# Three of eight key tiles of a softmax denominator summed by VectorE, the rest by GpSimd

### What does this kernel compute?

```python
xn = _layernorm(x)
c_q = xn @ W_DQ + b_DQ;  c_kv = xn @ W_DKV + b_DKV
q = concat([c_q @ W_UQ + b_UQ, c_q @ W_QR + b_QR])      # per head
k = concat([c_kv @ W_UK + b_UK, xn @ W_KR + b_KR])      # per head
attn = softmax(q @ k.T * scale, axis=-1)                # 4 x 8 x 1024 x 1024
o = attn @ (c_kv @ W_UV + b_UV)
x = x + o @ W_O + b_O + moe(xn)                         # 8 experts, top 2, exact gelu
```

### Which lines change?

In blocks 8 to 14 VectorE sums key tiles 0, 1 and 2 of the even units (heads 0 and 1) with one strided reduce, cut in four parts of 256 columns by three tiles: two in slot 5, one each in slots 6 and 7. GpSimd adds the other five key tiles to that sum, and all eight of the odd units, in the order 3, 5, 7, 6, 8, 9 to 15: twelve additions in a block, as before. No key tile is left over, so TensorE makes four products instead of eight. They move from the end of slot 3 to slot 5, between the context products and the maxima, and the biases take slot 3. In every second one of these blocks the sums live in `w1_t` and `w2_t`, so that GpSimd need not wait for the products of the block just before.

```diff
+SUMMED = 3
@@ aux_in_slot
+    if s in (3, 5) and is_late(b - 1):
+        use = ("bias", b + 1, 0) if s == 3 else ("sums", b - 1, 0)
@@ added
-    return ADDED if b < EXPERTS_AT // BLOCK else ADDED + 1
+    return KT if is_late(b) else ADDED
+
+def is_late(b):
+    return EXPERTS_AT // BLOCK <= b < NBLOCKS - 1
+
+def first_added(u):
+    return SUMMED if is_late(u // BLOCK) and u % 2 == 0 else 1
+
+ADD_ORDER = [u ^ 1 if u % BLOCK // 2 == SUMMED else u for u in range(UNITS)]
@@ buffers
+        def sums_place(b, pair):
+            if b % 2 == 1 or not is_late(b):
+                return psum[:, pair, :]
+            return [w1_t, w2_t][pair][:, :, :].rearrange("p a b -> p (a b)")[:, 0:2 * QC]
@@ GpSimd, add_probs
                 if kt == 1:
-                    if u >= BLOCK:
-                        pool.wait_ge(sums_ready, u // BLOCK)
+                    if b > 0:
+                        pool.wait_ge(sums_ready, b - 1 if is_late(b) else b)
                     before = probs[:, (u - 2) % PROBS, :]
                 else:
-                    pool.wait_ge(pool_added, ADDS[u - 2])
-                    before = psum[:, pair, :]
+                    if kt == first_added(u):
+                        pool.wait_ge(three_summed, sums_by(b))
+                    else:
+                        pool.wait_ge(pool_added, ADDS[u - 2])
+                    before = place
@@ ScalarE, exponentials (the ring of probs)
-                    if old % BLOCK // 2 < added(old // BLOCK):
+                    if old % BLOCK // 2 < SUMMED and first_added(old) == SUMMED:
+                        act.wait_ge(three_summed, sums_by(old // BLOCK))
+                    elif old % BLOCK // 2 < added(old // BLOCK):
@@ VectorE
+            def sum_three(b, part):
+                if part == 0:
+                    dve.wait_ge(probs_ready, b * BLOCK + 2 * SUMMED - 1)
+                    dve.wait_ge(sums_ready, max(b - 1, 1))
+                here = slice(part * QC // 2, (part + 1) * QC // 2)
+                dve.reduce_sum(sums_place(b, 0)[:, here], probs[:, 0:2 * SUMMED - 1:2, here].rearrange("p k n -> p n k"),
+                               AX.X).then_inc(three_summed, 1)
@@ VectorE, slot, behind the maxima of the slot
+                for part in {5: (0, 1), 6: (2,), 7: (3,)}.get(s, ()) if is_late(b) else ():
+                    sum_three(b, part)
@@ TensorE, slot
                 if u % 4 == 1 and u > 4 and u != EXPERTS_AT + 1:
                     add_contexts(u - 2)
+                joined = u % 4 == 1 and aux_in_slot(u) and aux_in_slot(u)[0] == "sums"
+                if joined:
+                    fill(aux_in_slot(u))
                 if u + LEAD < UNITS and u % 4 == 1 and u != EXPERTS_AT + 1:
                     maxima(u + LEAD)
@@
-                if aux_in_slot(u):
+                if aux_in_slot(u) and not joined:
                     fill(aux_in_slot(u))
```

More of the change, by code:

```diff
@@ L104, in added, with sums_by @@
         return ADDED - 2
-    return ADDED if b < EXPERTS_AT // BLOCK else ADDED + 1
-def is_added(u):
-    return 1 <= u % BLOCK // 2 < added(u // BLOCK)
-ADDS = [sum(is_added(v) for v in range(u + 1)) for u in range(UNITS)]
+    return KT if is_late(b) else ADDED
[3 more added lines that the diff above has]
+    return SUMMED if is_late(u // BLOCK) and u % 2 == 0 else 1
+def is_added(u):
+    return first_added(u) <= u % BLOCK // 2 < added(u // BLOCK)
+def sums_by(b):
+    return sum(is_late(c) for c in range(b + 1)) * 4
+ADD_ORDER = [u ^ 1 if u % BLOCK // 2 == SUMMED else u for u in range(UNITS)]
+ADDS = [sum(is_added(v) for v in ADD_ORDER[:ADD_ORDER.index(u) + 1]) for u in range(UNITS)]
+BLOCK_ADDS = [max(ADDS[b * BLOCK:(b + 1) * BLOCK]) for b in range(NBLOCKS)]
 FETCH_AT = {EXPERTS_AT + 2: (2, 0), EXPERTS_AT + 6: (3, 0), EXPERTS_AT + 14: (2, 1), EXPERTS_AT + 18: (3, 1),
@@ L289, in moe_transformer_layer @@
         pool_added = sem("pool_added")
+        three_summed = sem("three_summed")
         sums_ready = sem("sums_ready")
@@ L392, in in_block @@
             def in_block(b):
-                if b > 0:
+                if b > 0 and not is_late(b - 1):
                     move_sums(b - 1)
@@ L396, in in_block @@
                     move_bias(b + 1)
+                if is_late(b - 1):
+                    move_sums(b - 1)
                 if b > 0:
@@ L475, in add_probs @@
                 pool.wait_ge(probs_ready, u + 1)
-                kt, pair = u % BLOCK // 2, u % 2
+                b, kt, place = u // BLOCK, u % BLOCK // 2, sums_place(u // BLOCK, u % 2)
                 if kt == 1:
-                    if u >= BLOCK:
-                        pool.wait_ge(sums_ready, u // BLOCK)
+                    if b > 0:
+                        pool.wait_ge(sums_ready, b - 1 if is_late(b) else b)
                     before = probs[:, (u - 2) % PROBS, :]
                 else:
-                    pool.wait_ge(pool_added, ADDS[u - 2])
-                    before = psum[:, pair, :]
-                pool.tensor_tensor(psum[:, pair, :], before, probs[:, u % PROBS, :], ALU.add).then_inc(pool_added, 1)
+                    if kt == first_added(u):
[3 more added lines that the diff above has]
+                    before = place
+                pool.tensor_tensor(place, before, probs[:, u % PROBS, :], ALU.add).then_inc(pool_added, 1)
             def scale_context(b):
@@ L530, in _ @@
                     pool.wait_ge(routed, 1)
-                if is_added(u):
-                    add_probs(u)
+                if is_added(ADD_ORDER[u]):
+                    add_probs(ADD_ORDER[u])
                 if u >= BLOCK and u % BLOCK == 14:
@@ L1151, in add_sums @@
             def add_sums(b):
-                pe.wait_ge(pool_added, ADDS[(b + 1) * BLOCK - 1])
+                pe.wait_ge(pool_added, BLOCK_ADDS[b])
                 pe.wait_ge(probs_ready, (b + 1) * BLOCK)
@@ L1166, in sums_of @@
                     pair, here = h // 2, slice(h % 2 * QC, (h % 2 + 1) * QC)
-                    part = psum[:, pair, here] if kt < added(b) else \
+                    part = sums_place(b, pair)[:, here] if kt < added(b) else \
                         probs[:, (b * BLOCK + kt * 2 + pair) % PROBS, here]
@@ L1216, in add_contexts @@
                 if u == UNITS - 1:
-                    pe.wait_ge(pool_added, ADDS[UNITS - 1])
+                    pe.wait_ge(pool_added, BLOCK_ADDS[NBLOCKS - 1])
                     sums_of(b, 0, mx, False, False)
```

### What does the profiler show before the change?

How to read it: one execution, slowest core, us unless ns; L and a number is a source line. 1 busy time by engine, 2 the same in 40 slices (tenths; PEclk the granted TensorE clock), 3 DMA queues, 4 the chain that set the end, 5 groups by cost and what they waited for, 6 DMA issues and landing times.

```text
span 804.5 us, 12741 instructions
## 1 busy us (share of the span) xinstructions
PE 773.1 (96%) x4294; PEld 511.3 (64%) x4294; DVE 542.8 (67%) x1105; ACT 412.7 (51%) x621; POOL 593.7 (74%) x377
## 2 busy tenths in 40 slices
PE   6798989999999999999999999999999999999997
PEld 5454655655656565655889999966556666655543
DVE  5879875766757676756778787777666676766303
ACT  3365445555546555654443444455555655654552
POOL 2670268999999999994445555489879898797991
PEclk9899899999999999999999999999999999999999
DMA  9940000111111111114677777622302121000121
GB/s 253 192 113 0 2 7 22 47 38 48 52 38 45 37 49 41 46 37 143 172 212 213 212 220 212 180 41 43 58 9 41 28 42 28 15 11 7 42 61 32
DMA packets 62968, 62.17 MB, mean 77 GB/s; under 512 B 10551, under 2 KB 47287, under 8 KB 62871
## 3 DMA queue, kind: packets, MB, share of 16 engines
q1 hardware_dynamic: 48504, 43.59, 21.2%
q0 software_dynamic: 5696, 13.58, 6.7%
q10 hardware_dynamic: 8704, 4.20, 1.8%
HBM read 41.94 MB, written 18.88 MB: 76 GB/s over the span
## 4 chain that ended last, share of the span: by engine, by line
PE 82%; DVE 6%; issue 4%; DMA 3%; ACT 2%; POOL 1%; SPq 1%; DVEq 0%; ACTq 0%; POOLq 0%
PE ps L1245 16%; PE ps L1207 14%; PE ps L1232 14%; PE ps L1208 14%; PE ps L1294 6%; PE ps L1284 5%; PE ps L1169 5%; DMA w_t<-w 2%; PE ps L1131 2%; DVE mcol L1012 2%; PE ps L1176 2%; ACT probs L676 2%; POOL psum L484 1%; PE ps L1082 1%; PE ps L1275 1%
## 5 line engine op out<-in xcount | busy, mean ns | idle before, releaser
L1012 DVE TENSOR_REDUCE mcol<-ps 128x1 f32<-128x512 f32 x512 | 330.0, 686 | 168.5 <-PE ps L1245 167.6
L676 ACT ACTIVATE probs<-ps 128x1024 f32<-128x1024 f32 x256 | 259.2, 1027 | 235.2 <-PE ps L1208 222.2
L484 POOL TENSOR_TENSOR psum<-psum,probs 128x1024 f32<-128x1024 f32 x134 | 318.6, 2453 | 17.5 <-DVE slot_of L857 16.7
L1207 PE MATMUL ps<-q_hh,k_lh 128*128 128x512 f32 x512 | 208.8, 408 | 1.1 <-ACT probs L676 1.0
L1208 PE MATMUL ps<-q_l,k_h 67*128 67x512 f32 x512 | 203.8, 398 | 0.0
L1245 PE MATMUL ps<-k_lh,q_hh 128*128 128x512 f32 x512 | 177.3, 421 | 9.2 <-DVE mcol L1012 5.5
L1245 PEld LDWEIGHTS ps<-k_lh,q_hh 128*128 128x128 f32 x512 | 92.9, 191 | 91.0 <-issue 61.8
L509 POOL DMA_INDIRECT y_of_tokens<-y_out,dst_of x78 | 75.4, 967 | 78.9 <-DVE y_out L954 67.0
L1207 PEld LDWEIGHTS ps<-q_hh,k_lh 128*128 128x128 f32 x512 | 97.5, 190 | 43.6 <-issue 15.2
L1232 PE MATMUL ps<-probs,latent 128*32 128x512 f32 x1024 | 123.1, 598 | 1.2 <-ACT probs L676 1.2
L484 POOL TENSOR_TENSOR psum<-probs 128x1024 f32<-128x1024 f32 x32 | 78.1, 2450 | 62.1 <-ACT probs L676 31.4
(11 more groups left out here) (151 smaller groups left out, 577.7 us busy)
## 6 DMA issues: line engine op xcount, KB each, us to landing
w_t<-w SPq DMA_DIRECT2D x39, 258.5 KB, 2.8
w_t<-w SPq DMA_DIRECT2D x39, 256.0 KB, 3.1
x_sorted<-zero_row SPq DMA_DIRECT2D x1, 5070.0 KB, 32.4
xg<-x_sorted SPq DMA_DIRECT2D x39, 130.0 KB
stage<-x_normalised ACTq DMA_DIRECT2D x32, 128.0 KB, 2.1
acc<-y_of_tokens POOLq DMA_DIRECT2D x8, 512.0 KB, 5.9
packed_w<-reciprocals SPq DMA_DIRECT2D x15, 256.0 KB
acc<-x SPq DMA_DIRECT2D x4, 512.0 KB, 7.0
```

The lines of the kernel that those rows point to most:

```text
L484: pool.tensor_tensor(psum[:, pair, :], before, probs[:, u % PROBS, :], ALU.add).then_inc(pool_added, 1)
L676: act.activation(probs[:, u % PROBS, :], sc[u % 2], ACT.Exp, scale=SCALE).then_inc(probs_ready, 1)
L1012: dve.reduce_max(into[:, c:c + 1], mx[:, c * QC:(c + 1) * QC], AX.X).then_inc(max_done, 1)
L1207: pe.matmul(sc[u % 2][:, here], k_lh[:, at:at + P], q_hh[:, q, :], start=True, stop=False)
```

### How fast was the old version?

| what | value |
|---|---|
| median of 3 runs | 803.48 us (802.73 to 803.59) |
| profiled execution, its own time | 806.34 us |
| span of the profile | 804.5 us |
| TensorE matmul (PE) busy | 773.1 us (96%) |
| GpSimd (POOL) busy | 593.7 us (74%) |
| VectorE (DVE) busy | 542.8 us (67%) |
| ScalarE (ACT) busy | 412.7 us (51%) |
| chain of waits, share on PE | 82% |
| chain of waits, share on DVE | 6% |

### Did it help?

Change in run time: +0.78%.

| what | before | after |
|---|---|---|
| median | 803.5 us (802.73 to 803.59) | 809.69 us (809.34 to 809.99) |
| profiled execution, its own time | 806.34 us | 809.63 us |
| span of the profile | 804.5 us | 807.8 us |
| PE busy | 773.1 us | 771.6 us |
| DVE busy | 542.8 us | 567.3 us |

The change made the kernel slower: ratio 1.0078, 95% interval 1.0064 to 1.0092, 6.2 us. The profiled execution of before took 2.8 us more than its other runs, so the two traces differ by only 3.3 us. One name has to be put right: the stretch at 598 to 612 us of the earlier trace rows, called block 9 ahead of the prediction, is block 10.

A forecast was written before the change was run, and what follows sets the result against it. Where the change acts, TensorE was taken to bound the kernel. The terms summed as 803.5 - 7.9 (products) + 5.9 (waits for VectorE) = 801.5 us; the prediction was 801.3 us, range 798.0 to 804.8.

The forecast's parts named there:

- What the products are worth: TensorE, late blocks: four products fewer save 0.93 us, joining the rest to the contexts 0.2; 1.13 us a block, 7.9 in all.
- How long TensorE waits for VectorE: Slots 5 to 9: VectorE's 8.3 us of work against TensorE's 8.1; waits of about 0.85 us a block, 5.9 in all.
- GpSimd keeps up: Twelve additions of 2.37 us a block end 1 to 3 us ahead of the next block's slot 5 products: no wait.
- The strongest way to the other side: Strided reduce takes 1.3 us a part, TensorE waits over 2 us a block: 808 us; slower by over 0.2%: chance 0.16.

### Why was the prediction wrong?

The forecast was 801.3 us, with 798.0 to 804.8 as its range; the kernel took 809.69 us, slower than before by 0.78%. The main cause is the place and the length of VectorE's four reduces, the parts of the sum of three key tiles, in each of blocks 8 to 14, the late ones. They are 1.03 us each and stand behind the row maxima of slot 5 (a block has 16 slots), where TensorE has to follow them, because it may refill the buffer of the maxima only when VectorE has read it. With those reduces cut to 16 columns in five blocks and nothing else changed, the kernel took 802.72 us, 7.0 us less, and each of the five blocks was 1.52 us shorter; with full reduces, but two of them moved ahead of the maxima of slot 5, it took 803.02 us. The second cause is the order of GpSimd's additions in the blocks before the late ones: with the order of before put back there, the time was 2.45 us less. With the two reduces moved and that order put back the kernel took 799.83 us, 0.64% less than before.

**What the products are worth: right.** The forecast was 1.13 us a block for four products and one switch into and out of the 32-column products. Measured in blocks 9 to 14: 9.93 to 8.15 us, so 1.78 us less, from slot 1 to slot 5, and 8.74 - 8.15 = 0.59 us more from slot 5 to 9 in the blocks whose reduces were cut to 16 columns, so that TensorE waits for none. That is 1.19 us net. The Trainium skill's page "TensorEngine Tiling (Array Packing)", section "Key Properties", says that changing the tiling mode drains the engine. The first matmul behind the 32-column products took 0.50 against 0.40 us here, which fits that; it also took 0.50 us where TensorE had sat idle for 0.17 us and the mode was the same (at 771.37 us in the changed kernel).

**How long TensorE waits for VectorE: the step that failed most.** The forecast compared VectorE's work from the maxima of slot 5 to those of slot 9 with TensorE's and had TensorE wait 0.85 us a block, 5.9 us in all. It was 1.52 us in blocks 9 to 14 and 1.31 us in block 8, 10.4 us in all. Two things were mis-sized. A part occupied VectorE for 0.95 us (two in 1.90 us), not just under 0.9. And the 8.1 us with which I compared VectorE's 8.3 us of work still held the biases, which the change takes out of this stretch (0.23 us), so TensorE had only 7.9 us to cover. The comparison of sums also says too little: only the two halves of the maxima's buffer `mx` lie between the engines, so VectorE's backlog of two parts (1.90 us) reaches TensorE at once. Ahead of the maxima of slot 7 TensorE is idle for 0.48 us, and those of slots 7 and 8 take 1.00 instead of 0.62 us each. The 2.08 us in which VectorE is idle lie ahead of the maxima of slot 5 and are lost. With two of the parts moved into that idle time, the same work took 6.7 us less in all. VectorE's addition for `q_l`, 0.67 us, also lies in the stretch, and the 8.3 us left it out. It belongs to VectorE's unbroken 9.26 us, but TensorE did not wait for it: it stands behind the maxima of slot 8, and TensorE goes from the contexts of slot 9 to its maxima without a pause.

**The swapped additions: not in the prediction at all.** The line that orders the additions applies to every block. In block 0, where GpSimd is behind after the routing, ScalarE waited 3.56 instead of 1.00 us for GpSimd's addition of unit 6, and the contexts that close block 0 came 2.96 us later against their forerunners. Part of that is taken back at once (the next step is 1.4 us shorter), and 2.45 us are what the kernel takes less in the end without the swap. From the first contexts to the last ones ahead of the experts, the four traces of kernels with the swap there took 283.8, 283.8, 285.0 and 285.5 us, the four traces of kernels without it 281.6 to 281.9 us. So the swap costs 2 to 4 us in a single execution; in the two longer ones the next step was only 0.2 and 0.4 us shorter, and why is open.

**GpSimd keeps up: right in blocks 9 to 14, wrong at the end.** The forecast had GpSimd's last addition of a block 1 to 3 us ahead of the products of the sums. In blocks 9 to 14 TensorE's products follow the contexts without a gap. In block 14 the slots from 10 on have no maxima and are shorter, but the additions are as many. The last one ended at 776.36 us in the changed kernel, and TensorE waited for it. GpSimd's timeline at that place:

```profile
773.98 2.38 POOL L516 TENSOR_TENSOR w_t<-w_t,probs 128x1024 f32<-128x1024 f32 x1
```

and TensorE's, contexts and products of slot 5 in block 15:

```profile
773.89 1.92 PE L1277 MATMUL ps<-probs,latent 128*32 128x512 f32 x16
776.45 1.06 PE L1214 MATMUL ps<-w_t,packed_c 128*32 128x512 f32 x8 [0.64 <-issue]
```

The releaser is given as "issue", but GpSimd's addition ended 0.09 us ahead of the products. With two reduces moved ahead and the order of before put back, TensorE comes to this place earlier and waits 1.28 us. So block 15, where the forecast had a gain of 1.13 us, lost 0.33 us. No run took this wait away; it is read from the traces.

**The strongest way to the other side**, 808 us, had a part at 1.3 us, by its stride or against GpSimd. It did not come about: all 28 parts took 1.019 to 1.040 us, with GpSimd idle or adding. The time came out beyond 808 us by the other ways above.

With the measured sizes the sum closes: 803.5 - 6 x 1.19 (products) + 10.4 (waits for VectorE) + 0.3 (block 15) + 2.45 (swap) = 809.5 us against 809.69 us. What stays open is the mixture of experts between the two attention parts. From the last contexts before it to the first behind it single executions took 158.4 to 160.9 us, whatever the kernel, with no cause that I have shown. So traces of single executions differ by more or less than the medians.

### What carries over to other kernels?

Walk two coupled engines wait by wait, with the depth of the buffer between them, and do not compare sums of work over a stretch: idle time ahead of a wait does not pay for work behind it. A helper's work belongs into its idle time, and here moving two reduces by one step within a slot was worth 6.7 us with no instruction less. Take out of the stretch what the same change moves away. And read a diff for the places where it acts beyond its aim: one condition left out of an order list cost 2.45 us in blocks that had nothing to gain, and with both put right the idea made the kernel 0.64% faster than before.

### What did the hardware show that was not expected?

Whether VectorE is held up by GpSimd depends on VectorE's instruction. The strided sum of three tiles, SBUF to SBUF in float32, took 1.03 us for 128x768 elements beside running additions of GpSimd as well as without them. In the kernel whose parts copy 256 columns of one key tile instead, a tensor_scalar copy of 128x256 elements, also SBUF to SBUF, took about 0.28 us at its shortest, but 1.77 us when it started at 606.70 us: GpSimd's first of two additions ran from 605.90 us to 608.32 us, and the copy ended at 608.47 us. The next started at 609.59 us and ended at 610.98 us, behind the second addition, which ended at 610.83 us. The trace has 28 such copies. The 14 that started with GpSimd idle took 0.28 to 0.29 us. The 14 that started during an addition took 1.38 to 1.79 us, and each ended 0.15 to 0.16 us behind the end of that addition. So each waited for the running addition.

The Trainium skill's page "SBUF — State Buffer", section "SBUF: two separate sides", says that VectorE and GpSimd share one port pair as an exclusive lock, which VectorE's two-port modes need. The Trainium skill's page "VectorE: DVE Perf Modes", section "The perf-mode tier table (the rule you actually need)", has tensor_reduce in the plain mode only and float32 tensor_scalar in the doubled one. By that rule the trace agrees in both: none of the 28 reduces was held up, and each of the 14 copies was held until the addition ended.
